# Layer-normed context columns: made from a transposed load by GpSimd in place of TensorE's transposes, and the next keys' first half turned ahead of the division of the weights

**Trace summary.** How to read it: one execution, slowest core, us unless ns; L and a number is a source line. 1 busy time by engine, 2 the same in 40 slices (tenths; PEclk the granted TensorE clock), 3 DMA queues, 4 the chain that set the end, 5 groups by cost and what they waited for, 6 DMA issues and landing times.

```text
span 2380.1 us, 34542 instructions
## 1 busy us (share of the span) xinstructions
PE 2261.4 (95%) x13674; PEld 1920.6 (81%) x13674; DVE 1532.5 (64%) x3165; ACT 822.2 (35%) x1446; POOL 359.8 (15%) x312
## 2 busy tenths in 40 slices
PE   6999999999999999999889999999999999998679
PEld 5989989889899889988767777777777777777568
DVE  6877767677676767768666666666666665654242
ACT  2334343343433344343323333332333333332210
POOL 5333213233312333311000000000000000000000
PEclk8999999999999999999999999999999999999679
DMA  6110100110010110102210000000000000001114
GB/s 213 37 36 19 36 28 27 36 36 22 32 36 19 36 36 20 35 19 72 80 36 18 18 19 18 19 18 19 18 19 18 2 19 17 18 1 59 57 59 137
DMA packets 64416, 87.29 MB, mean 37 GB/s; under 512 B 5696, under 2 KB 55552, under 8 KB 64256
## 3 DMA queue, kind: packets, MB, share of 16 engines
q1 hardware_dynamic: 63680, 84.54, 11.1%
q10 hardware_dynamic: 576, 0.54, 0.1%
HBM read 84.02 MB, written 1.05 MB: 36 GB/s over the span
## 4 chain that ended last, share of the span: by engine, by line
PE 85%; DVE 10%; issue 2%; ACT 2%; ACTq 0%; DVEq 0%
PE bank L1673 13%; PE bank L1646 13%; PE bank L1926 9%; PE bank L1956 9%; PE bank L1911 7%; PE bank L1656 4%; PE bank L1983 2%; PE bank L1937 2%; PE bank L1619 2%; PE bank L1683 2%; DVE mx L866 1%; PE bank L2024 1%; PE bank L2007 1%; PE bank L2031 1%; PE bank L1999 1%
## 5 line engine op out<-in xcount | busy, mean ns | idle before, releaser
L493 ACT ACTIVATE probT_high<-bank 128x512 fp32r<-128x512 f32 x256 | 139.3, 596 | 460.1 <-PE bank L1656 460.1
L1673 PE MATMUL bank<-probT_high,ctx_high 128*128 128x256 f32 x1024 | 295.4, 288 | 1.7 <-DVE probT_low L886 1.6
L1673 PE MATMUL bank<-probT_high,ctx_low 128*128 128x256 f32 x1024 | 288.6, 282 | 0.0
L1673 PE MATMUL bank<-probT_low,ctx_high 128*128 128x256 f32 x1024 | 288.4, 282 | 0.0
L1956 PE MATMUL bank<-probT,ctx_buf 128*128 128x256 f32 x1024 | 238.0, 381 | 3.5 <-issue 2.9
L1926 PE MATMUL bank<-kcs,q_bd 128*128 128x512 f32 x512 | 232.9, 598 | 1.4 <-DVE kcs L1262 1.4
L1646 PE MATMUL bank<-ctxT_high,qp_high 128*128 128x512 f32 x512 | 213.0, 416 | 5.2 <-DVE qp_low L832 5.2
L1956 PEld LDWEIGHTS bank<-probT,ctx_buf 128*128 128x128 f32 x1024 | 189.0, 190 | 34.5 <-issue 6.4
L866 DVE TENSOR_REDUCE mx<-bank 128x1 f32<-128x1024 f32 x128 | 156.4, 1222 | 74.3 <-PE bank L1646 74.1
L1646 PE MATMUL bank<-ctxT_high,qp_low 128*128 128x512 f32 x512 | 202.3, 395 | 0.0
L1646 PE MATMUL bank<-ctxT_low,qp_high 128*128 128x512 f32 x512 | 200.8, 392 | 0.0
(11 more groups left out here) (316 smaller groups left out, 4371.1 us busy)
## 6 DMA issues: line engine op xcount, KB each, us to landing
ctxT_raw<-in_ctx_T SPq DMA_DIRECT2D x16, 1024.0 KB, 5.1
ctx_raw<-in_ctx SPq DMA_DIRECT2D x16, 1024.0 KB, 5.6
xn<-in_ctx SPq DMA_DIRECT2D x16, 1024.0 KB, 5.5
big<-in_L_ffn_W SPq DMA_DIRECT2D x8, 1024.0 KB, 8.1
ctx_buf<-in_L_ffn_W SPq DMA_DIRECT2D x4, 1024.0 KB, 8.6
rope<-in_L_ffn_W SPq DMA_DIRECT2D x2, 1024.0 KB, 6.1
kcs<-in_L_ffn_W SPq DMA_DIRECT2D x2, 1024.0 KB, 8.3
big<-in_L_xattn_Wq SPq DMA_DIRECT2D x1, 1024.0 KB, 5.2
```

What stands on the lines that cost most here:

```text
L493: act.activation(k.probT1[0][:, hf * 4:(hf + 1) * 4, pr * P:(pr + 1) * P], TP[hf].rearrange("p (c q) -> p c q", c=4), ACT.Copy).then_inc(k ...
L1673: m = pe.matmul(U[:, kk * 2 * P:(kk + 1) * 2 * P], k.ctx_hl[b][a][:, c, kk * P:(kk + 1) * P], k.probT1[p][:, c, :], start=c == 0 and a + p ...
```

**Old kernel.**

- median of three runs: 2379.67 us (2379.33 to 2381.23)
- the profiled execution: 2381.45 us, span 2380.1 us
- TensorE matmuls busy: 2261.4 us, 95% of the span
- VectorE busy: 1532.5 us, 64%
- ScalarE busy: 822.2 us, 35%
- GpSimd busy: 359.8 us, 15%, nearly all before 1200 us
- transposes of context rows in the fourth layer: 256, from 1156 to 2100 us
- GpSimd, one 128x512 subtraction (`ctxT_low`) / one multiplication (`ctxT_high`): 1343 / 1064 ns
- VectorE, one 128x512 subtraction from PSUM (`ctxT_low`): 685 ns
- VectorE, half of a unit's keys turned: 2 x 744 ns
- loads of 1 MB of weights of the fifth layer's kind: 5.2 to 8.6 us from issue to landing

**Reference program.**

```python
xc = layer_norm(ctx, gamma_x, beta_x)            # (16, 1024, 256)
xl = layer_norm(x, gamma_l, beta_l)              # (16, 64, 256)
q = xl @ Wq                                      # 8 heads of 64
kv = concat([xc, xl], axis=1) @ Wkv              # 1088 keys and values
k = rope(k)                                      # the positions of the context
w = softmax(q @ k.T / 8)
x = x + (w @ v) @ Wo
```

**Modification.**

- The layer-normed columns aren't transposed from the rows any more. The context is loaded a second time, from its transposed copy in memory, into `stage4`. GpSimd subtracts the mean and multiplies by the inverse deviation of each row of the context, both broadcast over the partitions and read by DMA in four pieces of 256 columns for each sequence. ScalarE copies the high part, now from SBUF, and GpSimd subtracts for the low part. The weight gamma goes into the key weights instead (`key_weights`).
- Means and inverse deviations are transposed once (two transposes), written to memory by one DMA and read back by the pieces.
- The rows are loaded straight into `ctx_buf` and normed and scaled in place, in the sequence's own first units and not one sequence ahead.
- VectorE turns the first half of the next keys ahead of dividing the weights in each unit; before it did so only in the third unit of each sequence.
- `row4` and `statsT4` lie where `Wq5` was. `Wq5` and `Wo5` of the fifth layer share one place, and are loaded anew for each tile of latents.

The rest of the diff is the renaming of semaphores, which share counts now.

```diff
     k.Wq1, k.WkT1, k.Wv1, k.Wo1 = (k.big[:, n * 2048:(n + 1) * 2048] for n in range(4))
     k.Wq1, k.Wv1 = (w.rearrange("p (k n) -> p k n", k=KD) for w in (k.Wq1, k.Wv1))
     k.WkT1, k.Wo1 = (w.rearrange("p (m d) -> p m d", m=M1) for w in (k.WkT1, k.Wo1))
-    k.Wq5, k.Wk5, k.Wv5, k.Wo5 = (k.big[:, n * 2048:(n + 1) * 2048] for n in range(4))
+    k.Wk5, k.Wq5, k.Wv5 = (k.big[:, n * 2048:(n + 1) * 2048] for n in range(1, 4))
+    k.Wo5 = k.Wq5
     k.Wq5, k.Wk5, k.Wv5 = (w.rearrange("p (k n) -> p k n", k=KD) for w in (k.Wq5, k.Wk5, k.Wv5))
     k.Wo5 = k.Wo5.rearrange("p (m d) -> p m d", m=M5)
...
     k.w_k4_hl = halves("w_k4", [P, KD, M4 * P], ctx)
     k.w_v4, k.rope4, k.gb4 = sb("w_v4", [P, KD, M4 * P]), sb("rope4", [P, 2, CTX]), sb("gb4", [P, 4, D])
     k.w_o4 = sb("w_o4", [P, M4, D])
-    k.raw4 = k.xn
+    k.stage4 = k.xn[:, :, :].rearrange("p t d -> p (t d)").rearrange("p (k c) -> p k c", k=KD)
+    k.row4 = [k.big[:, u * 2 * PIECE:(u + 1) * 2 * PIECE].rearrange("p (n c) -> p n c", n=2) for u in range(2)]
+    k.statsT4 = k.big[:, 4 * PIECE:4 * PIECE + 2 * P].rearrange("p (n c) -> p n c", n=2)
...
     sp.dma_start(k.w_r6[:, :, :], rows("L1_ffn_Wr")).then_inc(k.d_w6, 16)
     sp.dma_start(k.count6[:, :], g["count6"]).then_inc(k.d_w6, 16)
 
-    def raw_rows(b):
-        sp.dma_start(k.raw4[:, :, :], ctx_rows[b]).then_inc(k.d_raw, 16)
-
+    def columns4(b):
+        sp.dma_start(k.stage4, ctxT_rows[b]).then_inc(k.d_ctxT[b % 2], 16)
+    def pieces4(b, pieces):
+        for n in pieces:
+            at = 4 * b + n
+            if at >= 2:
+                sp.wait_ge(k.g4_normed, at - 1)
+            sp.dma_start(k.row4[at % 2], stats_flat[:, at * PIECE:(at + 1) * PIECE].partition_broadcast(P)
+                         ).then_inc(k.d_row[at % 2], 16)
+    def rows4(b):
+        sp.dma_start(k.ctx_buf[b % 2][:, :, :], ctx_rows[b]).then_inc(k.d_ctx[b % 2], 16)
+    Wo5_rows = g["L1_attn_Wpost"].rearrange("(m p) n -> p m n", p=P)
+    stats_flat = k.stats_rows.rearrange("s r p -> s (r p)")
     sp.wait_ge(k.p2_S, T - 1)
-    raw_rows(0)
+    columns4(0)
     sp.wait_ge(k.p1_S, 8 * (B - 1))
     sp.dma_start(k.w_k4[:, :, :], rows("L1_xattn_Wkv")[:, :, 0:M4 * P]).then_inc(k.d_g4, 16)
+    sp.dma_start(k.gamma4[:, :], g["gamma4"]).then_inc(k.d_g4, 16)
     sp.dma_start(k.w_q4[:, :, :], rows("L1_xattn_Wq")).then_inc(k.d_w4, 16)
+    sp.wait_ge(k.v4_stats, 2)
+    sp.dma_start(k.stats_rows.rearrange("s r p -> r s p"), k.statsT4).then_inc(k.d_row[0], 16)
+    sp.wait_ge(k.d_row[0], 16)
+    pieces4(0, range(0, 2))
     sp.wait_ge(k.p1_PV, 4 * (B - 1))
     for n, name in enumerate(("gamma_x", "beta_x", "gamma_l", "beta_l")):
         sp.dma_start(k.gb4[:, n, :], everywhere("L1_xattn_" + name)).then_inc(k.d_g4, 16)
     sp.dma_start(k.rope4[:, :, :], g["rope4"].rearrange("c p t -> p c t")).then_inc(k.d_w4, 16)
     sp.dma_start(k.w_v4[:, :, :], rows("L1_xattn_Wkv")[:, :, M4 * P:2 * M4 * P]).then_inc(k.d_w4, 16)
+    pieces4(0, range(2, 4))
     sp.wait_ge(k.p1_S, 8 * B)
     sp.dma_start(k.w_o4[:, :, :], rows("L1_xattn_Wo")).then_inc(k.d_w4, 16)
-    sp.wait_ge(k.v4_rows, 2)
-    raw_rows(1)
+    rows4(0)
+    sp.wait_ge(k.g_cT, 4 * B + 4)
+    columns4(1)
+    pieces4(1, range(4))
+    sp.wait_ge(k.p1_PV, 4 * B)
+    rows4(1)
     sp.wait_ge(k.v1_x, T)
     sp.dma_start(k.Wq5, rows("L1_attn_Wq")).then_inc(k.d_w5, 16)
     sp.dma_start(k.Wk5, rows("L1_attn_Wk")).then_inc(k.d_w5, 16)
-    sp.dma_start(k.Wv5, rows("L1_attn_Wv")).then_inc(k.d_w5, 16)
-    sp.wait_ge(k.v4_rows, 4)
-    raw_rows(2)
-    sp.wait_ge(k.p2_S, T)
-    sp.dma_start(k.Wo5, rows("L1_attn_Wpost")).then_inc(k.d_w5, 16)
-    for b in range(3, B):
-        sp.wait_ge(k.v4_rows, 2 * b)
-        raw_rows(b)
+    for t in range(T):
+        if t >= 2:
+            sp.wait_ge(k.p5_out, t - 1)
+            sp.dma_start(k.Wq5, rows("L1_attn_Wq")).then_inc(k.d_w5, 16)
+        if t:
+            sp.wait_ge(k.p4_A, 8 * t)
+            rows4(2 * t + 1)
+        if t < T - 1:
+            sp.wait_ge(k.g_cT, 4 * B + 4 * (2 * t + 2))
+            columns4(2 * t + 2)
+            pieces4(2 * t + 2, range(0, 2))
+        if t == 0:
+            sp.wait_ge(k.p2_S, T)
...
+            sp.dma_start(k.Wv5, rows("L1_attn_Wv")).then_inc(k.d_w5, 16)
+        else:
+            sp.wait_ge(k.p5_qkv, 3 * t - 2)
+            sp.dma_start(k.Wo5, Wo5_rows).then_inc(k.d_w5, 16)
+        if t < T - 1:
+            pieces4(2 * t + 2, range(2, 4))
+            sp.wait_ge(k.p4_A, 8 * t + 4)
+            rows4(2 * t + 2)
+            sp.wait_ge(k.g_cT, 4 * B + 4 * (2 * t + 3))
+            columns4(2 * t + 3)
+            pieces4(2 * t + 3, range(4))
+    sp.wait_ge(k.p5_out, T - 1)
+    sp.dma_start(k.Wq5, rows("L1_attn_Wq")).then_inc(k.d_w5, 16)
...
         rows(b, 1)
 
 
-    pool.wait_ge(k.d_g4, 5 * 16)
-    for kk in range(KD):
-        split(k.w_k4, *k.w_k4_hl, slice(kk, kk + 1), slice(0, M4 * P)).then_inc(k.g4_made, 1)
+    def columns_normed4(b):
+        pool.wait_ge(k.d_ctxT[b % 2], 16 * (B // 2 + b // 2 + 1))
+        for n in range(4):
+            row, at = k.row4[n % 2], k.stage4[:, :, n * PIECE:(n + 1) * PIECE]
+            pool.wait_ge(k.d_row[n % 2], 16 * (2 * b + n // 2 + 2 - n % 2))
+            pool.tensor_tensor(at, at, row[:, 0:1, :].broadcast_to([P, KD, PIECE]), ALU.subtract).then_inc(own.sem, 1)
+            pool.wait_ge(own.sem, own.next())
+            pool.tensor_tensor(at, at, row[:, 1:2, :].broadcast_to([P, KD, PIECE]),
+                               ALU.mult).then_inc(k.g4_normed, 1)
+    def columns_low4(b):
+        for hf in range(2):
+            cols = slice(hf * BANK, (hf + 1) * BANK)
+            for kk in range(KD):
+                pool.wait_ge(k.a4_cT, 4 * b + 2 * hf + kk + 1)
+                pool.tensor_tensor(k.ctxT_hl4[1][:, kk, cols], k.stage4[:, kk, cols], k.ctxT_hl4[0][:, kk, cols],
+                                   ALU.subtract).then_inc(k.g_cT, 1)
+    columns_normed4(0)
+    columns_low4(0)
     pool.wait_ge(k.v1_x, T)
-    pool.wait_ge(k.g4_made, 2)
+    pool.wait_ge(k.g_cT, 4 * B + 4)
     for u in range(2):
         pool.memset(k.lat4[u][S:P, :, :], 0.0).then_inc(k.g4_made, 1)
-        pool.wait_ge(k.g4_made, 2 * u + 3)
+        pool.wait_ge(k.g4_made, 2 * u + 1)
         pool.memset(k.probT4[u][S:P, KC, :], 0.0).then_inc(k.g4_made, 1)
-        pool.wait_ge(k.g4_made, 2 * u + 4)
+        pool.wait_ge(k.g4_made, 2 * u + 2)
+    columns_normed4(1)
     masked_keys(T - 1)
+    columns_low4(1)
+    columns_normed4(2)
+    columns_low4(2)
+    columns_normed4(3)
     pool.wait_ge(k.v3_x, T)
     pool.wait_ge(k.g2_km, 2 * T)
     pool.memset(k.qz5[:, :, :], 0.0).then_inc(k.g5_zero, 1)
...
     pool.memset(k.k_bd5[:, :, :, :, :], 0.0).then_inc(k.g5_zero, 1)
     pool.wait_ge(k.g5_zero, 2)
     pool.memset(k.vbd5[:, :, :, :, :], 0.0).then_inc(k.g5_zero, 1)
+    for b in range(3, B):
+        columns_low4(b)
+        if b + 1 < B:
+            columns_normed4(b + 1)
     meet(pool, k, 1)
 
 
...
 
     SPS, MISC, U = k.banks[1], bank(k, 6), bank(k, 7)
 
-    def context_columns(b, kk, hf):
-
-        act.wait_ge(k.p4_cT, 2 * (2 * b + kk) + hf + 1)
-        if b and kk == 0:
-            act.wait_ge(k.p4_K, 8 * b - 1 + hf)
-        act.activation(k.ctxT_hl4[0][:, kk, hf * BANK:(hf + 1) * BANK], TP[hf], ACT.Copy).then_inc(k.a4_cT, 1)
+    def context_columns(b):
+        for hf in range(2):
+            cols = slice(hf * BANK, (hf + 1) * BANK)
+            act.wait_ge(k.g4_normed, 4 * b + 2 * hf + 2)
+            if b:
+                act.wait_ge(k.p4_K, 8 * b - 1 + hf)
+            else:
+                act.wait_ge(k.p1_PV, 4 * B)
+            for kk in range(KD):
+                act.activation(k.ctxT_hl4[0][:, kk, cols], k.stage4[:, kk, cols], ACT.Copy).then_inc(k.a4_cT, 1)
 
...
             q, b = 8 * t + n, 2 * t + n // 4
             if t < T - 1 and n == 1:
                 latents4_deviation(t + 1, 2)
+            exponentials4(q)
             if n % 4 == 2 and b + 1 < B:
-                context_columns(b + 1, 0, 0)
-                context_columns(b + 1, 0, 1)
-            exponentials4(q)
+                context_columns(b + 1)
 
             if t == 1 and n == 1:
                 squares(T - 1, TP[0])
                 compressed(T - 1, TP[0])
             if t < T - 1 and n == 0:
                 latents4_deviation(t + 1, 1)
-            if n % 4 == 2 and b + 1 < B:
-                context_columns(b + 1, 1, 0)
-                context_columns(b + 1, 1, 1)
             if t and n == 2:
                 deviation5(t - 1)
             if t and n == 3:
...
     def context_deviations():
         dve.wait_ge(k.a4_sd, 1)
-        dve.reciprocal(k.rstd_c[:, :], k.rstd_c[:, :]).then_inc(own.sem, 1)
-        dve.wait_ge(own.sem, own.next())
+        dve.reciprocal(k.rstd_c[:, :], k.rstd_c[:, :]).then_inc(k.v4_stats, 1)
+    def context_stats_rows():
+        dve.wait_ge(k.p4_stats, 1)
```

(175 more changed lines are left out.)

6 lines of the change are left out of this document (3 added, 3 removed).

**Forecast.** The prediction took TensorE to bound the fourth layer's units. Its sum was 2379.7 - 27.7 - 5 - 4.1 - 1 + 2 = 2343.9 us, stated as 2345 us, between 2333 and 2360.

**After the run.** Faster: a run takes 1.3% less time than it did.

The changed kernel takes 2350.7 us (median of four runs, 2347.05 to 2351.53), the kernel before 2380.14 us (four runs, 2379.33 to 2381.23). The ratio is 0.9873, with a 95% interval of 0.9856 to 0.9890: it is 29.4 us faster. The forecast was 2345 us, 2333 to 2360.

The account below looks back on a forecast made before the run.

Parts of the forecast that it names:

- 0.109 us for a transpose: On TensorE in the fourth layer, each removed transpose was said to hold the engine 0.109 us; 254 make 27.7 us.
- 5 us for 64 changes of operand: Around TensorE's groups of four transposes, an estimated 0.08 us for each of 64 operand changes, 5 us more gained.
- the waits for the low part of the columns: TensorE's waits for the low part of the columns in the fourth layer were to go, gaining 4.1 us in all.
- the start of the layer: The fourth layer's start was to lose its chain of transposing, copying and subtracting, gaining an estimated 1 us.
- the late load of the last tile's query weights: In the fifth layer, loading these only after the predecessor's output product, about 2194.1 us, was charged 2 us.
- the new order of VectorE: In the units, weights come little later and turned keys earlier, both covered by TensorE's own work; given nothing.
- GpSimd's work may slow VectorE: In the fourth layer, GpSimd's work may slow VectorE's operations, but VectorE has a third of its time free; nothing charged.
- The way to a slower kernel: GpSimd's columns come late, TensorE stands 3 us or more in 15 sequences, about 2389 us; slower had chance 0.04.

**Why the forecast was right, and where its terms were off.**

**The main cause.** TensorE sets the time of the fourth layer's units: it is busy for 197.6 to 198.7 of 200 us, before and after. The change takes the 256 transposes of the context off it and adds two. One holds it for 0.108 us, so they are worth 27.4 us, against 29.4 us measured for the whole change. It was tested backwards: with 16 spare transposes for each of 15 sequences put back into the changed kernel, read from weights and waited for by nobody, it took 2380.5 us, 0.9996 of the kernel before. The units in which they stand became 1.73 to 1.79 us longer each, 26.3 us in all, and that is what the test shows for 240 of the 254. That the time came back in full is in part luck: this kernel also waited 5.8 us for latent keys, where the changed kernel waited 0.3, and 2.5 us of other losses were gone. The 16 transposes of the first sequence were not put back. Nothing else of the change was undone in it.

**The forecast took 0.109 us for a transpose**, from the distance of the starts of eight transposes and the next matmul: right. The other ways to read the trace are not: the duration in the rows is 273 ns, since matmuls overlap, and the group's busy time over its count is 0.14 us, since each run of four or eight ends with a tail that overlaps the next matmul.

**It added 5 us for 64 changes of operand**, an estimate with no row behind it: wrong. In the unit shown, the distances from the first transpose of a run to the next matmul are 0.80, 0.43 and 0.44 us, 1.67 for all sixteen, and without them the unit is 1.73 us shorter. That leaves 0.06 us for the changes of operand where the estimate had 0.3. This is the largest term that was mis-sized.

**It took 4.1 us for the waits for the low part of the columns,** their sum in the trace of the kernel before: somewhat low. The 15 units are 5.9 us shorter beyond their transposes. No run took these waits away alone.

**It gave 1 us to the start of the layer.** The lead was 2.55 us at the first scores, with 1.7 us of transposes in it and about 1.7 us lost to the clock ahead of it. So 2.5 us came from elsewhere: two waits of TensorE for VectorE between 1080 and 1144 us, 1.9 and 0.6 us, are gone. VectorE no longer norms rows between the last units of the first layer, which is the likely reason; the trace fits it, and no run tested it alone.

**It charged 2 us for the late load of the last tile's query weights:** nearly nothing. Their product starts 0.1 us later relative to the output product before it, and waits for VectorE's columns as before.

**It gave nothing to the new order of VectorE,** the keys' first half turned ahead of the division of the weights: nearly right. The order alone in the kernel before gave 0.9997 (0.9988 to 1.0007), and the old order put back into the changed kernel 0.9883 against 0.9873. The traces of both pairs show 1.4 to 1.8 us in the units. So the new order is worth about a twentieth of what the transposes are.

**It said that GpSimd's work may slow VectorE, which has a third of its time free, and that TensorE covers it:** this step failed, and cost 3.0 us, or 4.7 us with the fall of the clock behind one of the waits. VectorE's free time is an average; in the fourth unit of the layer four norms of rows ran beside operations of GpSimd and took 4.59 us in place of 1.36. The maximum of the next scores came 1.5 us late, and a product of the second layer that waits for the chain behind it made TensorE stand 2.2 us in place of 0.8. With GpSimd's norm left out on 248 of 256 columns TensorE's unit behind it went from 18.95 to 15.85 us, its length before the change, four later units lost their extra 0.3 to 0.5 us each, and the kernel took 2343.7 us, 0.9841 against 0.9873. VectorE's busy time shows it too: it lost 64 subtractions of 0.685 us, 44 us, and stayed at 1532 us. The norms of the context's rows alone grew from 51 to 72 us in all. The Trainium skill, "SBUF — State Buffer", section "Who interferes with whom", says that VectorE and GpSimd share one pair of ports as a lock for the whole instruction, and that VectorE's `tensor_scalar` can take both pairs and so contend. The trace agrees: the four norms advance by about one for each of GpSimd's operations of 1.3 us, and over 1215 to 2140 us of the changed kernel the norms take a mean of 0.40 us where GpSimd stands and 1.00 us where it works for most of their time. The division of the weights, also a `tensor_scalar`, takes 0.79 and 1.24 us. Not only `tensor_scalar` is stretched: VectorE's operation for `lat`, with both tensors in SBUF, takes 0.41 and 0.90 us. What reads PSUM keeps its duration beside GpSimd: 1.22 us for the maximum of 1,024 scores and 0.74 us for a quarter of the turning.

**TensorE's clock, which the forecast left out.** Busy time by window, in the changed kernel:

```profile
1147.00:1151.00 4.00, 3.47 (x16) 3.47 (x17) 0.81 (x2) 0.00 (x0) 0.00 (x0) 0.57 0.00 0
1242.00:1248.00 6.00, 6.00 (x25) 5.08 (x25) 2.50 (x8) 0.00 (x0) 0.00 (x0) 0.72 0.00 0
2140.00:2146.00 6.00, 5.33 (x17) 4.43 (x18) 1.11 (x3) 0.57 (x2) 0.00 (x0) 0.72 0.01 3
```

and at the same work in the kernel before:

```profile
1150.00:1154.00 4.00, 3.30 (x27) 3.30 (x28) 0.98 (x3) 0.00 (x0) 0.00 (x0) 1.00 0.11 38
1246.00:1252.00 6.00, 6.00 (x38) 5.46 (x38) 4.20 (x12) 0.47 (x1) 0.00 (x0) 1.00 0.01 3
2172.00:2178.00 6.00, 5.58 (x33) 5.06 (x34) 1.85 (x5) 1.23 (x3) 0.00 (x0) 1.00 0.01 3
```

The column before the last two is the granted clock: behind a wait of 1.6, 2.2 and 2.9 us it was at the lower level (1.2 GHz) for a part of the stretch, where the kernel before kept the upper one (2.4 GHz) behind waits of 1.6, 0.8 and 2.9 us. Behind the last wait, sixteen matmuls of the average took 5.38 us in place of 3.69. A fall costs 1.7 us there and the three together about 5 us in the profiled execution. Only the middle one belongs to the change: it came in each profile in which the wait ahead of it was 1.4 us or more (the changed kernel, that with spare transposes, that with the old order), and in none where it was 0.8. The other two stand behind waits that the change did not touch, and came and went: the last was there in the kernel before with the new order alone (0.72 in that stretch), and not with GpSimd's norm off, so they are chance as far as these runs tell. So a difference of 2 or 3 us between single executions says little. The missing last fall is also why the profiled execution with GpSimd's norm off was 6.3 us shorter than that of the changed kernel where its units gained 4.8 us (the middle fall is in these 4.8).

**The sum again, from the traces:** 27.4 for the transposes, 5.9 for waits at them, 1.9 for the order, 2.5 at the end of the first layer; less 1.4 for the wait in unit 5 and 1.6 for four others, less 5.0 for three falls of the clock, less 0.1 for the load. That is 29.6 of the span's 30.1 us. The forecast's sum was a gain of 35.8 us. It had 13.3 us too much: 5.0 for changes of operand, 0.3 for the transposes, and 3.0 for GpSimd's effect and 5.0 for the clock that it left out. It had 7.1 us too little: 1.8 for the waits, 1.5 at the start, 1.9 for the load and 1.9 for the order. The mechanism and its main term were right; that the rest came to only 6 us was partly luck, since the errors cancelled by half.

**The way to a slower kernel, GpSimd's columns coming late, did not come about:** no wait of TensorE for them stands in the trace, although columns, pieces and weights are loaded through one list.

**What to carry to other kernels.**

Where one engine is full, work moved off it is worth the distance between starts, times the count, and that can be read from the timeline to a hundredth of a microsecond; durations overstate it (273 ns for a transpose that costs 108). Work moved to GpSimd isn't free just because GpSimd and VectorE have time on average: look at which of VectorE's operations between SBUF and SBUF stand ahead of something that the full engine waits for, and put GpSimd's work beside others. A short wait on TensorE can cost more than its length: here waits of 1.4 to 2.9 us were followed by 1.7 us of loss to the lower clock, in some executions.

**What was not expected of the hardware.**

- Four norms of 128x256 on VectorE, 0.32 us apart when alone, took 4.59 us beside operations of GpSimd of 1.3 us: the slower engine set the pace. The longest single norm of the layer was 1.5 us, against 0.41 before the change. VectorE's operations out of PSUM beside the same work of GpSimd were not longer.
- With spare transposes in it, one unit was 1.7 us longer, and that moved GpSimd's work onto the division of the weights of the next unit (1.52 us in place of 0.79) and made waits of 5.8 us in all, where the changed kernel had 0.3: such contention depends on where the two lists meet, and not on how much either does.
- The granted clock fell behind a wait of 2.9 us in four of the six kernels' profiles and not in two, with the same work around it.
- The loads grew three- to fourfold in the units, from 17 GB/s to 59 to 73, with 64 broadcast pieces read back from memory, and nothing on TensorE waited for them.
